# Reading the expert list once per loop turn on TensorE, in a kernel of four convolution layers and a mixture of experts

**Trace summary.** The page is one execution under the profiler, slowest core; times in us unless marked ns, Lnnn a source line. Parts: engine busy times, 40 slices in busy tenths (PEclk is TensorE's granted clock), DMA queues, the critical chain, the costliest instruction groups (busy, mean ns, idle before and its releaser), DMA issues.

```text
span 1093.7 us, 25283 instructions
## 1 busy us (share of the span) xinstructions
PE 715.3 (65%) x8355; PEld 594.8 (54%) x8356; DVE 737.7 (67%) x1806; ACT 572.6 (52%) x1249; POOL 547.9 (50%) x759
## 2 busy tenths in 40 slices
PE   0049154789486968689486897728888888888000
PEld 0038154667485747667485566616676676766000
DVE  8978844659666895759666899425555555655863
ACT  7628841029610792029501597516666666666754
POOL 2114212316542473416542387867676676666683
PEclk9999676889798988989797896559999999999655
DMA  7900699993699819993699100124444444442231
GB/s 289 351 1 10 176 314 386 384 346 133 198 387 340 327 36 357 385 331 142 196 388 408 67 1 3 38 91 135 136 139 134 129 136 138 142 137 91 63 111 72
DMA packets 123815, 209.14 MB, mean 191 GB/s; under 512 B 18892, under 2 KB 45784, under 8 KB 123096
## 3 DMA queue, kind: packets, MB, share of 16 engines
q1 hardware_dynamic: 115544, 191.28, 49.8%
q0 software_dynamic: 8192, 16.79, 4.8%
HBM read 168.97 MB, written 39.06 MB: 190 GB/s over the span
## 4 chain that ended last, share of the span: by engine, by line
issue 31%; POOL 25%; DVE 18%; PE 15%; ACT 6%; DMA 3%; POOLq 1%; ACTq 0%; SPq 0%; DVEq 0%
POOL zbuf L553 6%; POOL rstd_of L542 5%; DVE glu_work L1620 4%; PE bank L1097 4%; DVE glu_work L1628 3%; PE bank L960 3%; PE bank L938 3%; PE bank L1115 3%; POOL z_sorted L605 3%; POOL toep L619 3%; ACT toep L871 2%; POOL sums L533 1%; DMA toep<-kernels_dram 1%; POOL rstd_of L520 1%; POOL mean_of L538 1%
## 5 line engine op out<-in xcount | busy, mean ns | idle before, releaser
L960 PE MATMUL bank<-zbuf,toep 128*128 128x128 f16 (+3 forms) x3328 | 145.1, 205 | 100.0 <-DVE zbuf L1310 75.3
L960 PEld LDWEIGHTS bank<-zbuf,toep 128*128 128x128 f16 x3328 | 141.3, 102 | 104.5 <-issue 50.7
L553 POOL TENSOR_TENSOR zbuf<-zbuf,w_cur 128x256 f32<-128x256 f32 x120 | 88.6, 740 | 169.1 <-DVE zbuf L1373 169.1
L1097 PE MATMUL bank<-toep 128*128 128x256 f16 x1152 | 143.7, 275 | 30.8 <-issue 21.2
L605 POOL DMA_INDIRECT z_sorted<-toep x128 | 127.3, 994 | 54.7 <-issue 29.2
L995 PE MATMUL bank<-wo_cur,glu_work 128*128 128x256 f32 x512 | 139.0, 418 | 6.9 <-ACT glu_work L777 6.6
L1097 PEld LDWEIGHTS bank<-toep 128*128 x1152 | 105.1, 98 | 65.1 <-issue 53.0
L1373 DVE TENSOR_REDUCE zbuf<-bank 128x256 f32<-128x512 f32 x128 | 87.0, 687 | 73.1 <-PE bank L960 73.1
L777 ACT ACTIVATE glu_work<-bank,unscale_cur 128x512 f32<-128x512 f32 x64 | 42.7, 667 | 170.6 <-PE bank L982 170.6
L995 PEld LDWEIGHTS bank<-wo_cur,glu_work 128*128 128x128 f32 x512 | 99.0, 204 | 49.0 <-ACT glu_work L777 18.7
L1612 DVE SCALAR_TENSOR_TENSOR toep<-bank,toep 128x256 f16<-128x256 f32 x96 | 40.7, 424 | 112.2 <-ACT toep L871 112.2
(11 more groups left out here) (241 smaller groups left out, 1530.5 us busy)
## 6 DMA issues: line engine op xcount, KB each, us to landing
toep<-kernels_dram SPq DMA_DIRECT2D x104, 1024.0 KB, 14.1
glu_work<-kernels_dram SPq DMA_DIRECT2D x16, 1024.0 KB, 14.1
z_sorted<-ln_tmp SPq DMA_DIRECT2D x4, 3072.0 KB, 23.9
toep<-z_sorted SPq DMA_DIRECT2D x96, 128.0 KB, 2.2
y_sorted<-toep SPq DMA_DIRECT2D x96, 128.0 KB, 1.7
toep_last<-kernels_dram SPq DMA_DIRECT2D x8, 1024.0 KB, 14.1
hres<-in_x SPq DMA_DIRECT2D x1, 4096.0 KB, 13.0
toep<-in_x SPq DMA_DIRECT2D x1, 4096.0 KB, 24.1
```

The costliest lines, as they stand in the source:

```text
L553: G.tensor_tensor(y, y, w, ALU.mult).then_inc(s_yw, 1)
L960: last = MM(dst[:, d * (B // 4):, :], toep_slot(g)[:, c, d * P:(d + 1) * P, k], z_conv[:, 0:QUADS - d * (B // 4), g * GROUP + c].rearrange ...
L1097: last = MM(out[:, piece % 2 * XP:(piece % 2 + 1) * XP], w1_row[:, pw, bass.ds(e + piece * P, P)], xT[:, k % 2, px * XP:(px + 1) * XP], st ...
```

**Timings so far.**

- median of 3 runs: 1093.9 us (1093.74 to 1101.35)
- the profiled execution's own time: 1095.41 us
- its span: 1093.7 us
- mean granted TensorE clock: 0.862
- busy share of the span: PE 65%, DVE 67%, ACT 52%, POOL 50%

**Reference program.**

```
x = hidden_states.reshape(-1, H)                      # 8192 x 128
probs = softmax(x @ router_w.T)                       # 8 experts
topk_weights, selected_experts = lax.top_k(probs, 2)
out = 0
for e in range(8):
    ew = sum(topk_weights * (selected_experts == e), axis=-1, keepdims=True)
    h = x @ w1[e].T                                   # 128 -> 512
    y = h[:, 256:] * silu(h[:, :256]) @ w2[e].T       # 256 -> 128
    out = out + y * ew
```

**Modification.** The owners are read several at a time. `owners` issues one load instruction for all the tiles of a turn and the four before it, so that the outputs of the tiles n-2 have their registers too; the assertions are left out. There is one such load in front of step 0 (4 values), one at the first step of each turn (12 values, inside the loop), and one at the first step behind the loop (8 values). The loop begins at tile 4 and not at tile 6, so that each load begins at a multiple of four entries, and the list itself is moved to a multiple of four words in its buffer. The bounds of the loop move for PE, ACT and DVE alike, and the number of turns stays 11; the steps behind the loop are now 92 to 97.

```
+LOOPED = 4
+TURNS = (EXPERT_TILES - 1 - LOOPED) // UNROLL
+LAST_STEPS = LOOPED + TURNS * UNROLL
...
-    def straight(n, new_turn=False):
-        step(n, n % RING, lambda o, d: (n + o) // d, new_turn)
-    turns = (EXPERT_TILES - 1 - 6) // UNROLL
-    for n in range(6):
+    def straight(n):
+        step(n, n % RING, lambda o, d: (n + o) // d, n)
+    for n in range(LOOPED):
         straight(n)
-    with eng.Fori(0, turns) as i:
-        for n in range(6, 6 + UNROLL):
-            step(i * UNROLL + n, n % RING, lambda o, d, n=n: i * (UNROLL // d) + (n + o) // d, n < 8)
-    for n in range(6 + turns * UNROLL, EXPERT_TILES + 2):
-        straight(n, n < 8 + turns * UNROLL)
+    with eng.Fori(0, TURNS) as i:
+        for n in range(LOOPED, LOOPED + UNROLL):
+            step(i * UNROLL + n, n % RING, lambda o, d, n=n: i * (UNROLL // d) + (n + o) // d, n)
+    for n in range(LAST_STEPS, EXPERT_TILES + 2):
+        straight(n)
...
         owner_f = part(MOST_X)
+        at[0] = -(-at[0] // 4) * 4
         owner_of = part(EXPERT_TILES).bitcast(I32)
...
-            def expert(k, n):
-                experts[k] = pe.value_load(owner_of[0:1, bass.ds(n, 1)], min_val=0, max_val=(E - 1) * WE)
-
-            def step(n, k, div, new_turn):
+            def owners(n, at_step, behind, ahead):
+
+                _, values = nc.values_load_multi_w_load_instructions(
+                    owner_of[0:1, bass.ds(n - behind, behind + ahead)], engines=(mybir.EngineType.PE,), min_val=0,
+                    max_val=(E - 1) * WE, skip_runtime_bounds_check_because="the owner is the minimum with E - 1, times WE")
+                for j in range(behind + ahead):
+                    experts[at_step - behind + j] = values[j]
+
+            def step(n, k, div, at_step):
...
-                    expert(k, n)
-                    e = experts[k]
+                    if in_loop and at_step == LOOPED:
+                        owners(n, at_step, LOOPED, UNROLL)
+                    elif at_step == 0:
+                        owners(n, at_step, 0, LOOPED)
+                    elif at_step == LAST_STEPS:
+                        owners(n, at_step, LOOPED, EXPERT_TILES - LAST_STEPS)
+                    e = experts[at_step]
...
-                    if new_turn:
-
-                        expert(m, n - 2)
-                    e = experts[m]
+                    e = experts[at_step - 2]
```

**Estimate beforehand.** PE with its owner reads was taken as the bound, losing mainly at turns. Tiles 0 to 4 at 10.81 us, 91 steps of 2.60 (236.6) and 1.1 for the load give 248.5 against 274.10: 25.6 gained, 1093.9 to 1068 us, range 1064 to 1077.

**Effect.** Faster: a run takes 2.5% less time than it did.

The changed kernel takes 1069.3 us (median of 4 runs, 1067.38 to 1073.18) against 1095.86 us of the kernel before (4 runs). The ratio is 0.9751 with a 95% interval of 0.9716 to 0.9785. The forecast was 1068 us. The profiled execution has a span of 1068.8 us.

What follows compares the result with a forecast made beforehand.

Steps and rivals of the forecast that it cites:

- The late steps and the ring: Experts' loop: a wait cycle through ACT and DVE, without PE, sets each step at 2.59 or 2.60 us after the change.
- PE's own need of 2.38 us: Experts' loop: without any read PE would need 2.63 - 0.25 = 2.38 us for a step.
- The lead: Steps after a turn's first: PE wins back 0.21 us in each against ACT and DVE, 1.5 us in seven.
- The turn's first step: Start of each eight-tile turn: the remaining load's and branch's 0.73 us is hidden in full behind ACT and DVE.
- a limit of 1.38: At the turn: PE's hidden layer may begin up to 1.38 us behind its rows' low half without delaying ACT and DVE.
- the reserve: At the turn: a gap on PE of up to 1.03 us is hidden, and this slack is whole again by the next turn.
- the allowance of 1.1 us: Load of twelve values: 0.1 us per turn beyond what is hidden, 1.1 us in eleven turns.
- What a read costs: PE's owner reads: 0.63 us each ahead of the output, priced whole; dropping the assertion makes a load cost the same or less.
- G of 0.73 us: Turn's first step on PE: branch, read and assertion together, 3.11 - 2.38 = 0.73 us.
- The words one after another: Load of twelve: words fetched singly; 1140 us at 0.63 us a word, gain gone at 0.24; chance 0.10.
- A queue of 64: PE's reads: if TensorE's queue were filled, all would lie behind queued matmuls and the 1.1 us allowed would be 0.
- POOL: Indirect transfers: 2.55 us per tile, close under 2.60; its 9.80 us idle covers a lag of 0.1 us per tile.

Runs made afterwards that it cites:

- Experiments 1 and 2: DVE's low half of the earlier product moved ahead of the next rows' low half: kernel before 1097.15 us, changed kernel 1060.88 us.
- experiment 3: Kernel before with its ten single reads per turn, but without their assertions: 1071.27 us, ratio 0.9748.
- experiment 7: Changed kernel with the load of twelve issued twice, every second value taken from the second: 1087.45 us, ratio 0.9952.
- experiment 10: Changed kernel with DVE's order swapped and the load of twelve split, eight at the first step, four at the third: 1065.69 us.
- Experiment 2: Changed kernel with DVE's low half of the earlier product moved ahead of the next rows' low half: 1060.88 us, ratio 0.9662.
- experiments 10 and 11: Changed kernel, DVE's order swapped, load split: eight plus four in turns of 8 tiles 1065.69 us; turns of 16 tiles, further loads of four, 1061.63 us.
- experiment 4: Changed kernel with the assertions kept, 24 instructions behind the load of twelve: 1133.62 us, ratio 1.0322.

**Why the prediction was right, and where it wasn't.**

- **The late steps and the ring**: right. 2.59 us a step with 0.22 us of wait for the rows' low half, and a ring of 2.59 us that PE doesn't interrupt. Experiments 1 and 2 show it.
- **PE's own need of 2.38 us**: mis-sized. Behind a long step it does one in 2.21 us (856.99 - 854.78). I had taken 0.39 us from the transposes to the next hidden layer from a step in which PE waited; without a wait it is 0.23. The lead is won back in two steps, not four. The forecast doesn't feel it, since the ring sets the late steps either way.
- **The turn's first step**: right in its outcome. It begins 1.29 us behind the low half of its rows (852.52 - 851.23), where I had reckoned 0.35 + 0.73 = 1.08 and a limit of 1.38. So the load of twelve is longer than a read with assertion (3.33 against 3.11 us a step), 0.09 us of the reserve were left, and the allowance of 1.1 us wasn't spent: 26.6 us of stage, 25.6 forecast. The limit bears out where the gap is small: in experiment 3 a hidden layer began 1.40 us behind (846.00 - 844.60), and the ring lost 0.03. Beyond it the full gap is paid, since the product then begins 0.72 us behind silu (816.11 - 815.39 in experiment 7) and not the 0.63 that I took. That the load just fits is luck: no row had priced it, and most of one more group of four words, 0.16 of its 0.25 us, would have been paid at each turn.
- **What a read costs**: wrong in its parts. I priced a read whole, by 0.63 us ahead of the output, and left the assertion at "0 or less". In a late step the read with its assertion sticks out by 0.42 us (2.63 against 2.21), 0.3 of it the assertion and 0.13 the read. The G of 0.73 us at the turn, which I called branch, read and assertion, is 0.90 against 2.21, and about half of it, 0.44 by experiment 10, is the branch, which no edit of the reads removes. So the forecast, which rested on fewer reads, was met, though dropping the assertions alone would have done.
- **The words one after another** (first rival): it doesn't happen with the aligned list and does without it, in about 0.25 us a word, and then the kernel is 1.05% slower than before. I had no row for it, and the chance of 0.10 stood on nothing but the number of instructions. The rule of the Trainium skill in "Runtime: NRT & Kernel Launch", instruction fetch mechanics, 200 ns per register in bulk too, is near to what the unaligned list shows; the aligned one is at 0.25 us per four words, and there the rule doesn't hold. The page has its loads from HBM, and the list here lies in SBUF.
- **A queue of 64** (the Trainium skill, "TensorE: Matmul & The Clock Gate", detail on the array): if it were filled, it would hide any of these reads. The trace disagrees: a second load lengthened the turn's first step by 1.12 to 1.21 us, and even a single read without assertion shows with 0.13.
- **POOL**: right that it becomes nearly as tight. Its wait ahead of the first unpaced gather fell from 9.80 to 7.18 us; the next 7 us taken from PE would use it up. Experiment 2 shows it: 10.4 us less of stage, the wait down to 0.30, and only 6.7 us less to the end.
- **A rival that I missed**: a longer gap at the turn costs more than its length, because the clock falls behind it. In the changed kernel the gap was 0.90 us and the clock stayed at 1.00.

**What to carry to other kernels.**

When a sequencer's control work shows as idle time of an engine, price its instructions apart: here the two assertion instructions behind a load cost 0.3 us and decided, while the load beside them stuck out by 0.13 us in a late step. Look for the ring of waits that runs without the engine you relieve; it says in advance how much of the relief arrives (here it allows a step each 2.59 us, where PE alone would take 2.21) and how long a stall it will absorb. And follow each gain to the engine that paces the end: the further shortening of PE's stage in experiments 10 and 11 brought nothing, since POOL had no pause left.

**What the runs showed of the hardware that I had not expected.**

- A load of several words costs about 0.25 us for each group of four when it begins at a multiple of four words, and about 0.25 us for each word when it begins one word off: twelve words 3.33 against 5.54 us in the step.
- An assertion instruction on PE's sequencer costs 0.153 us (24 of them: 7.00 against 3.33 us), and the branch of a turn about 0.44 us (3.08 against 2.64).
- After 2.00 us without work the granted clock of TensorE was found at 0.65 in the next step of one turn of experiment 7, and after 4.57 us in experiment 4 twelve matmuls took 2.74 us instead of 1.48; after another gap of 2.06 us it stayed at 1.00.
